# A twelve-sublayer decoder: three attention stages rebuilt in one change

**Profiler page.** The page is one execution under the profiler, slowest core; times in us unless marked ns, Lnnn a source line. Parts: engine busy times, 40 slices in busy tenths (PEclk is TensorE's granted clock), DMA queues, the critical chain, the costliest instruction groups (busy, mean ns, idle before and its releaser), DMA issues. The chain is left out here.

```text
span 1998.1 us, 27236 instructions
## 1 busy us (share of the span) xinstructions
PE 1640.5 (82%) x9029; PEld 1001.7 (50%) x9029; DVE 1299.5 (65%) x2639; ACT 1036.3 (52%) x2058; POOL 617.1 (31%) x560
## 2 busy tenths in 40 slices
PE   6967899999999787999879798884999777359924
PEld 3753466666777534565633476451222434217712
DVE  3766877676765346887466456258999477824477
ACT  2013555555554146988358276137998323324525
POOL 0404443231300005988152230025950001208610
PEclk9979999999999998999989799895555688578959
DMA  5000000000000110110144000038999300020000
GB/s 208 28 1 27 1 1 1 1 1 1 1 1 1 45 38 22 53 43 33 25 87 75 27 1 1 24 140 151 184 180 185 79 1 5 0 84 1 2 0 22
DMA packets 196794, 88.98 MB, mean 45 GB/s; under 512 B 189072, under 2 KB 190224, under 8 KB 194992
## 3 DMA queue, kind: packets, MB, share of 16 engines
q1 hardware_dynamic: 196512, 86.85, 19.1%
q10 hardware_dynamic: 144, 0.39, 0.1%
HBM read 39.44 MB, written 1.11 MB: 20 GB/s over the span
## 5 line engine op out<-in xcount | busy, mean ns | idle before, releaser
L1213 POOL TENSOR_TENSOR ss_u<-dx,b_rows 128x512 f32<-128x512 f32 x128 | 159.0, 1274 | 242.5 <-POOLq L181 226.3
L2136 ACT ACTIVATE qc_p<-qc_s,qc_bias,sq 128x1024 int16<-128x1024 f32 x128 | 154.1, 1204 | 17.5 <-DVE qc_bias L2102 6.7
L1295 DVE TENSOR_TENSOR_SCAN ss_h<-ss_decay,ss_u 128x512 f32<-128x512 f32 x128 | 146.5, 1204 | 24.4 <-PE ss_ht L1253 18.5
L932 ACT ACTIVATE gq_p<-gq_s,gq_bias,gq_rq 128x512 f32<-128x512 f32 x128 | 98.5, 773 | 119.0 <-DVE gq_bias L1002 118.9
L865 POOL TENSOR_TENSOR gq_xw<-gq_x,weights 128x512 f32<-128x512 f32 x48 | 67.8, 1413 | 297.3 <-ACT gq_x L892 296.6
L2100 DVE TENSOR_REDUCE qc_mx<-qc_s 128x1 f32<-128x1024 f32 x128 | 155.4, 1214 | 5.6 <-PE qc_s L2035 5.6
L2035 PE MATMUL qc_s<-kT,qT 64*128 64x512 bf16 x256 | 130.7, 617 | 14.3 <-ACT qc_p L2136 6.7
L1267 PE MATMUL ss_acc<-ss_hc,consts 128*128 128x512 f32 x256 | 131.0, 595 | 0.0
L800 PE MATMUL gq_s<-gq_KT,gq_QT 128*128 128x512 f32 x256 | 121.2, 596 | 3.6 <-ACT gq_p L932 3.6
L822 PE MATMUL gq_o<-gq_pT,gq_V 128*128 128x256 f32 x512 | 121.2, 379 | 1.4 <-DVE gq_pT L1036 1.4
L999 DVE TENSOR_REDUCE gq_mx<-gq_s 128x1 f32<-128x512 f32 x128 | 88.3, 691 | 43.4 <-PE gq_s L800 43.0
(11 more groups left out here) (570 smaller groups left out, 4002.0 us busy)
## 6 DMA issues: line engine op xcount, KB each, us to landing
b_rows<-b_rows SPq DMA_DIRECT2D x16, 512.0 KB, 3.6
weights<-in_weights SPq DMA_DIRECT2D x1, 6152.0 KB, 18.4
weights<-in_weights SPq DMA_DIRECT2D x1, 5248.0 KB, 16.7
weights<-in_weights SPq DMA_DIRECT2D x1, 3072.0 KB, 9.5
weights<-in_weights SPq DMA_DIRECT2D x1, 2156.0 KB, 7.4
qc_pT<-qc_p SPq DMA_TRANSPOSE x128, 3.3
weights<-in_weights SPq DMA_DIRECT2D x1, 1410.0 KB, 9.0
weights<-in_weights SPq DMA_DIRECT2D x1, 1282.0 KB, 5.6
```

The lines of the kernel that those rows point to most:

```text
L932: nc.scalar.activation(pr[c % 2][:, t, :], sc[t][:, :], ACT.Exp, bias=bias[:, c, t:t + 1], scale=rq[b % 2][:, t, u:u + 1], accum_out=sm[:, ...
L1213: nc.gpsimd.tensor_tensor(u_in[i % 3][:, :], dx[:, m, hf * HT:hf * HT + HT], rows.rows[c % 2][:, n % rows.NEACH, :], ALU.mult).then_inc(in ...
L1295: nc.vector.tensor_tensor_scan(h[group % 2][:, m, :], decay[i % 2][:].rearrange("p b t -> p (b t)"), u_in[i % 3][:, :], 0.0, ALU.mult, ALU ...
L2136: nc.scalar.activation(pi[i % R][:, :], sc[i % 3][:, :], ACT.Exp, bias=bias[:, i:i + 1], scale=sq[:, t, h:h + 1], accum_out=sm[:, i:i + 1] ...
```

**Starting point.**

| quantity | value |
|---|---|
| median of the timed runs | 1996.32 us |
| profiled execution: its time, its span | 2000.01 us, 1998.1 us |
| PE, PEld, DVE, ACT, POOL busy | 82%, 50%, 65%, 52%, 31% of the span |
| L0_attn's core, first score matmul to last output copy | 57.5 to 122.4 us |
| L1_ffn's block, its 64 units | 1143.8 to 1236 us |
| L3_xattn's core, first to last score matmul | 1807.8 to 1893.2 us |

**Task.**

```python
# L0_attn: causal linear attention, 16 heads of 16 channels, chunks of 64 tokens
kv = jnp.cumsum(jnp.einsum('bhncd,bhnce->bhnde', kc, vc), axis=2)
kv = jnp.concatenate([jnp.zeros_like(kv[:, :, :1]), kv[:, :, :-1]], axis=2)
inter = jnp.einsum('bhncd,bhnde->bhnce', qc, kv)
s = jnp.where(mask, jnp.einsum('bhncd,bhnmd->bhncm', qc, kc), 0.0)
o = inter + jnp.einsum('bhncm,bhnmd->bhncd', s, vc)
...
# L1_ffn: 16 heads of queries, one key and value per token, picked by a gate
k_shared = jnp.einsum('bth,bthd->btd', indicator, k)
v_shared = jnp.einsum('bth,bthd->btd', gating_top1, v)
att = jnp.einsum('bhqd,bkd->bhqk', q, k_shared) * (1.0 / math.sqrt(hd))
y = softmax(causal(att)) @ v_shared
...
# L3_xattn: matrix memory with exponential gates
ig, fg = x @ Wi + bi, x @ Wf + bf
D = jnp.exp(log_D - max_log_D)          # decays from cumulated log_sigmoid(fg), and ig
C = qk * D
h = (C / (jnp.maximum(abs(C.sum(-1)), exp(-max_log_D)) + EPS)) @ vh
hn = (h - mu) * jax.lax.rsqrt(var + EPS) * ln_scale
```

**Change tried.** L0_attn's core becomes `chunked_core`: the scores keep only the two diagonal 128x128 blocks of a head, and the first 128 tokens of a batch reach the later ones through a state (keys times values) made once per batch. In L1_ffn queries and keys are each split into three bf16 terms, stacked in eight groups of 16 rows, queries turned by DMA; scores become bf16 matmuls without masked keys, and odd units' transposes are copied by DVE, ahead of that turn's maxima. L3_xattn becomes one block: gates in one 48-row product, scans by halves of the tokens, three of four batches' norm inside the core's loop, and the residual and layer norm behind it.

```diff
-        causal_core(g, q1, kT, heads(v), 16, heads(o), lanes=g.lanes)
+        chunked_core(g, q1, kT, heads(v), heads(o), g.lanes)
...
+def chunked_core(g, q, kT, v, o, lanes):
...
+            def turn_keys(b):
+                if b >= 1:
+                    nc.tensor.wait_ge(stated, 2 * b)
+                for c in range(2):
+                    last = nc.tensor.transpose(pst[:, c, :], kT[:, c, b * S:b * S + P], g.ident)
+                last.then_inc(keys_turned, 1)
+            def sum_keys(b):
+                nc.tensor.wait_ge(keys_stored, b + 1)
+                for c in range(2):
+                    last = nc.tensor.matmul(pst[:, 2 + c, :], kd[:, c, :], v[:, 2 * b, 8 * c:8 * c + 8, :], start=True, stop=True)
+                last.then_inc(summed, 1)
+            def scores(u):
...
+                for t in range(2):
+                    t0 = b * S + t * P
+                    last = nc.tensor.matmul(sc[u % 3][:, t, :], kT[:, c, t0:t0 + P], qm[b % 2][:, h % 8, c, t * P:t * P + P],
+                                            start=True, stop=True)
+            def outputs(i):
...
+                nc.tensor.matmul(po[i % 2][:, P:S], state[b % 2][:, c // 2, 4 * (c % 2):4 * (c % 2) + 4, :],
+                                 q[:, c // 2, b * S + P:b * S + S], start=True, stop=False)
...
+                        nc.vector.tensor_tensor(w[u % 8][:], sc[u % 3][:], g.keep3[:, 0:3:2, :], ALU.mult).then_inc(weighted, 1)
...
 def L1_ffn(g, W, weights):
...
-                    nc.tensor.matmul(s, qT[:, h // 8, b * S + t * P:b * S + t * P + P],
-                                     km[:, h % 8, b * S:b * S + P * (t + 1)], start=True, stop=False)
+                    nc.tensor.matmul(s, qT[:, 2 * b + t, h, :], kT[:, 2 * b:2 * b + t + 1, :], start=True, stop=False)
...
+                def first_term(t):
+                    act.wait_ge(qstored, t + 1)
+                    if t >= 4:
+                        act.wait_ge(qout[t % 4], 32)
+                    nc.scalar.copy(qs[t % 4][:, :, 0:3, :], qf[t % 2][:].unsqueeze(2).to_broadcast([P, 16, 3, 16])).then_inc(qfirst, 1)
+                def second_term(t):
+                    act.wait_ge(qrest, t + 1)
+                    nc.scalar.copy(qs[t % 4][:, :, 3:6, :], qf[t % 2][:].unsqueeze(2).to_broadcast([P, 16, 3, 16])).then_inc(qsecond, 1)
...
-                    if i >= 3:
+                    if i >= 3 and i % 2 == 1:
                         u = i - 3
...
-                        nc.scalar.copy(prT[u % 8][:], pt[u % 2]).then_inc(copied, 1)
+                        nc.scalar.copy(prT[u % 8][:], pt[u % 2]).then_inc(copied_even, 1)
...
+                def third_term(t):
+                    pool.wait_ge(qsecond, t + 1)
+                    nc.gpsimd.tensor_tensor(qs[t % 4][:, :, 6:8, :], qf[t % 2][:].unsqueeze(2).to_broadcast([P, 16, 2, 16]),
+                                            qs[t % 4][:, :, 3:5, :], ALU.subtract).then_inc(qmade, 1)
...
-                for b in range(B):
-                    pool.wait_ge(kstored, 2 * b + 2)
-                    for j in range(8):
-                        nc.gpsimd.tensor_scalar(km[:, j, b * S:b * S + S], kT[:, b * S:b * S + S], g.eighth[:, j:j + 1], None,
-                                                ALU.mult).then_inc(masked, 1)
...
+                for t in range(NT):
+                    sp.wait_ge(qmade, t + 1)
+                    for c in range(2):
+                        sp.dma_start(qT[:, t, 8 * c:8 * c + 8, :], qs[t % 4][:, 8 * c:8 * c + 8].rearrange("p h j d -> p (h j d)"),
+                                     transpose=True).then_inc(qout[t % 4], 16)
...
+                def store_turned(u):
+                    dve.wait_ge(turned, u + 1)
+                    if u >= 8 and u % 4 == 1:
+                        dve.wait_ge(used, u // 4 - 1)
+                    nc.vector.tensor_copy(prT[u % 8][:], pt[u % 2]).then_inc(copied_odd, 1)
...
+                for u in range(U + 10):
+                    if u >= 5 and u % 2 == 1 and u - 4 < U:
+                        store_turned(u - 4)
                     if u < U:
                         dve.wait_ge(scored, u + 1)
...
+def L3_xattn(g, W, weights):
...
+            def gate_products(n):
+                for i in range(6):
+                    last = nc.tensor.matmul(pm[n][0:48, :], wif[:, i, :], (g.XT if i < 2 else g.CT)[:, i % 2, n * 512:n * 512 + 512],
+                                            start=(i == 0), stop=(i == 5))
+                last.then_inc(gates, 1)
...
+                gate_products(0)
+                gate_products(1)
+                turn_gates(0)
+                pe.wait_ge(gstored, 2)
+                pe.wait_ge(parts_made, 1)
+                turn_gates(1)
+                pe.wait_ge(parts_made, 2)
+                pe.wait_ge(ahead_sum, ahead.count)
+                ahead.total(pot[:].rearrange("p t h d -> p (t h d)")[:, 0:ahead.ngroups], ahead_total)
+                for i in range(U + 6):
+                    if i < U:
+                        scores(i)
...
+                gate_steps(0)
+                gate_steps(1)
...
+                    if u >= 6 and (u - 6) % 4 == 3 and u - 6 < U:
+                        finish_group((u - 6) // 4)
+                        if (u - 6) // 4 in (3, 7, 11):
+                            steps = memory_steps((u - 6) // 16)
+                    elif u < U:
+                        next(steps, None)
+                    if u in (36, 52, 68):
+                        variance_steps((u - 36) // 16)
+                invert(0, slice(0, 3))
+                result(0)
+                for _ in memory_steps(3):
+                    pass
+                result(1)
+                variance_steps(3)
+                fin.variance(0)
+                result(2)
+                invert(1, slice(3, 4))
+                result(3)
+                fin.variance(1)
+                fin.normalise(0)
+                fin.normalise(1)
...
-FUSED = {4, 5, 7, 9}
+FUSED = {4, 5, 7, 9, 10}
```

More of the change, by code:

```diff
@@ L1662, in outputs @@
                 b = i // 4
-                nc.tensor.wait_ge(copied, 4 * i + 4)
+                for parity in copied:
+                    nc.tensor.wait_ge(parity, 2 * i + 2)
                 if i == 0:
@@ L2636, in _, with mask_queries, compare, weigh @@
                 sp.wait_ge(ctx_in, 16)
+                if weights is not None:
+                    sp.wait_ge(g.weights_in, weights)
+            @block.gpsimd
+            def _(pool):
+                def mask_queries(b):
+                    if b >= 2:
+                        pool.wait_ge(scored, 16 * (b - 1))
+                    for j in range(8):
+                        nc.gpsimd.tensor_scalar(qm[b % 2][:, j], g.XT[:, :, b * S:b * S + S], g.eighth[:, j:j + 1], 0.25,
+                                                ALU.mult, ALU.mult).then_inc(q_masked, 1)
+                def compare(first, last):
+                    for i in range(first, last):
+                        ahead.compare(i, compared, made)
+                def weigh(b):
+                    pool.wait_ge(squared, b + 1)
+                    hb = h[:, 2 * b:2 * b + 2].rearrange("p t h d -> p t (h d)")
+                    nc.gpsimd.tensor_tensor(hb, hb, mid(ln, 2), ALU.mult).then_inc(ln_weighted, 1)
+                nc.gpsimd.memset(parts[:, :], 0.0).then_inc(zeroed, 1)
+                nc.gpsimd.memset(v[:, :, :, 16:17], 1.0).then_inc(ones_made, 1)
+                mask_queries(0)
+                mask_queries(1)
+                pool.wait_ge(zeroed, 3)
+                compare(0, 5)
+                mask_queries(2)
+                weigh(0)
+                mask_queries(3)
+                compare(5, 7)
+                weigh(1)
+                compare(7, 11)
+                weigh(2)
+                compare(11, ahead.count)
+                weigh(3)
+                pool.wait_ge(made, ahead.count)
@@ new lines, in outputs @@
+            def outputs(i):
+                b, c = i // 4, i % 4
+                nc.tensor.wait_ge(weighted, 4 * i + 4)
+                if i == 0:
+                    nc.tensor.wait_ge(zeroed, 3)
+                if c == 0:
+                    nc.tensor.wait_ge(v_made, 2 * b + 2)
+                if i >= 2:
+                    nc.tensor.wait_ge(out_stored, i - 1)
+                for k in range(4):
+                    nc.tensor.matmul(po[i % 2][32 * k:32 * k + 17, :], v[:, 2 * b, 4 * c + k, :],
+                                     w[(4 * i + k) % 8][:, 0:2, :].rearrange("p a b -> p (a b)"), start=True, stop=False)
+                for k in range(4):
+                    last = nc.tensor.matmul(po[i % 2][32 * k:32 * k + 17, P:S], v[:, 2 * b + 1, 4 * c + k, :],
+                                            w[(4 * i + k) % 8][:, 2, :], start=False, stop=True)
+                last.then_inc(used, 1)
@@ new lines, in turn_gates @@
+            def turn_gates(n):
+                nc.tensor.wait_ge(a_made, n + 1)
+                nc.tensor.wait_ge(fm_made, n + 1)
```

(242 more changed lines are left out.)

552 lines of the change are left out of this document (221 added, 331 removed).

**Effect.** Faster: a run takes 2.3% less time than it did.

The changed kernel takes 1950.82 us (median of four runs, 1947.48 to 1953.52) against 1996.42 us for the kernel before on the same chip: ratio 0.9769, 95% interval 0.9753 to 0.9785, 45.6 us faster. The forecast was 1940 us, with 1918 to 1964 as its range.

What follows compares the result with a forecast made beforehand. PE was taken to pace the first attention and the old shared-key core, another engine the new one; 1996.3 - 11 - 11 - 36 = 1938, leaned to 1940 us for lost hand-offs, 8 times in 10 within 1918 to 1964.

Steps and rivals of the forecast that it cites:

- the stages add up: Whole kernel: three stages change, each on its own stretch of a serial program, so their gains add to 1938 us.
- -11, -11 and -36: Net us forecast for first attention, shared-key attention and memory attention, in that order, taken from 1996.3 us.
- the shared-key core: Shared-key attention's 64 heads: bf16 terms relieve PE, another engine limits; 92 us becomes 77, so -15 us.
- the shared-key start: Shared-key attention before its first head: building the bf16 terms and turning them by DMA costs an estimated +4 us.
- the first attention (5.4): First attention, PE-paced: narrower scores save 16 us, key turns, sums and state matmuls return 5; net about -11 us.
- the memory attention's tail: After the memory core: three of four batches' norm moves into idle DVE slots, stage change and layer norm fused; -14 us.
- the gate products: Memory attention's start: one 48-wide product in place of two 16-wide ones halves 19.7 us of PE; -10 us.
- the overlap: Memory attention's start: the serial 26 us of scans and weight sums overlap with the products and each other; -12 us.
- TensorE paces the first attention: First attention: over 64 heads PE is busy 63.6 of 69 us, so PE sets the pace.
- The rival, a granted clock that stays at half in the two cores: Shared-key and memory cores: PE work doubles in price, about +25 and +75 us, near 2038; slower by over 0.3%: 0.04.
- about 73 us, or 1.13 a head: Shared-key 64 heads: DVE's 54.8 us plus an estimated 18 us of copies; 1.2 us a head with hand-offs.
- what the state gives back: First attention: per-batch key turns and sums and the 16 state matmuls cost an estimated 5 us of the saving.

**Why the prediction's range held, and which of its terms were off.**

**The outcome and its cause.** The kernel went from 1996.4 to 1950.8 us, ratio 0.9769 (0.9753 to 0.9785). The gain is the sum of three stages. With the memory attention alone put back the kernel took 1974.9 us, 24 us more; with the shared-key attention alone put back, 1967.8 us, 17 us more; what is left, about 5 us, is put down to the first attention, which no run put back alone; the traces read 5.6 us there. In the shared-key attention the main cause is that the stacked bf16 scores take TensorE off the path: its score products went from 67.9 to 31.4 us, and it was busy for 90.1 of 90.1 us and is now busy for 59.7 of 66.6. With the bf16 scores kept and the split of the copies taken back, nothing was lost (1949.6 us). In the memory attention two things carry the gain: half of TensorE's gate products are gone, which gave 9.8 us (with the products made twice the first score came 43.6 us after the sublayer before instead of 33.8), and the scans, the weight sums and the norm overlap with other work.

**Right: the stages add up, and each was read from its own stretch.** The forecast summed -11, -11 and -36 to 1938 and leaned to 1940. The range held the time. That the time did not come nearer to the range's upper end is partly luck: the kernel gained 45.6 us and not 58, and the shared-key core, which gave 8.4 us more than forecast, made up for about half of what the shared-key start (4.3 us), the first attention (5.4) and the memory attention's tail (8.0) gave less. Ahead of the memory attention's first score the forecast was nearly right in both parts: 9.8 us from the gate products where it had 10, and the 10.5 us that remain of 20.3 for the overlap where it had 12. That TensorE paces the first attention held too: with the 16 state products left out its core became 6.4 us shorter. The rival, a granted clock that stays at half in the two cores, did not come about: the two cores show 0.95 and 0.97.

**Right in direction, mis-sized: the shared-key core, -15 forecast, -23.4 measured.** The step that failed was "about 73 us, or 1.13 a head" on VectorE and 1.2 us with hand-offs. I had added an estimated 18 us of copies in full to VectorE's 54.8 us. Measured, they add 11: VectorE is busy 63.5 us with them and 52.5 with all copies on ScalarE, and a unit takes 1.05 us. The split of the copies was also not needed for it: with all copies on ScalarE and the bf16 scores kept, the kernel took 1949.6 us, no difference. That run showed on ScalarE why summed durations mislead: exponentials of 374 and 477 ns and a copy of 479 ns, as recorded in the kernel before, add up to 1.33 us but go through every 1.03 us when they stand ready behind each other, an overlap of (1.33 - 1.03)/3 = 0.10 us per instruction. The Trainium skill, ScalarE: Activation LUTs, section "What ACT_TABLE_LOAD costs", says that back-to-back ACTIVATEs overlap by about 93 ns; this run agrees, with 0.10 us over two ACTIVATEs and a copy.

**Mis-sized: the start of the shared-key attention, +4 forecast, +8.3 measured.** I had counted the work of building the terms, not the loop through its buffers. ScalarE stores a query tile, GpSimd takes its remainder and only then makes the third term of the tile before, and ScalarE's next store waits for that: 3.2 us a tile. With four buffers in place of two a tile took 2.5 us and the first maximum came 31.1 us after the first key product, not 35.0. By the trace the loop is thus 3.9 of the 8.3 us, close to the whole of what the forecast missed.

**Mis-sized: the first attention, -11 forecast, -5.6 measured.** The core became 5.2 us shorter, from 61.8 to 56.6 us between its first and last score; in all six traces with the whole new core it is 56.6 to 56.8. The term that was too small is what the state gives back, 5 us by my estimate. With the 16 state products left out the core took 50.2 us, so they alone cost 6.4 us, 0.40 us each; key turns and sums add an estimated 2.7 us (four batches of 0.22 + 0.45 us, by the spacing of their neighbours in the trace). 5.2 + 6.4 + 2.7 = 14.3 us is then what the narrower products saved, where I had 16 for the scores. Not all of it is theirs: each head's first output product also shrank from 256 to 128 columns, which the forecast left out, and a group of four heads takes 0.34 us there and not 0.44, an estimated 1.6 us in 16 groups. That leaves the scores about 12.7 us.

**Wrong: the tail of the memory attention, -14 forecast, -6.0 measured.** I had said that three of four batches move into the core's idle VectorE slots. Only the first half of the norm moves. The timeline of DVE behind the last output copy (start us, us, line, operands) shows what stays:

```profile
1855.48 0.75 DVE L2820 RECIPROCAL mc_var<-mc_var 128x96 f32<-128x96 f32 x1 [0.79 <-ACT mc_var L2719]
1856.26 0.69 DVE L2825 TENSOR_TENSOR mc_ctok<-mc_ctok,mc_var 128x512 f32<-128x512 f32 x1
1857.06 1.68 DVE L2826 TENSOR_TENSOR Y<-X,mc_ctok 128x512 f32<-128x512 f32 x1
1858.78 0.75 DVE L368 BATCH_NORM_STATS2 stats<-Y 128x6 f32<-128x256 f32 x2
...
1869.01 0.69 DVE L2825 TENSOR_TENSOR mc_ctok<-mc_ctok,mc_var 128x512 f32<-128x512 f32 x1
1869.81 0.69 DVE L2826 TENSOR_TENSOR Y<-X,mc_ctok 128x512 f32<-128x512 f32 x1
1870.53 0.75 DVE L368 BATCH_NORM_STATS2 stats<-Y 128x6 f32<-128x256 f32 x2
...
1876.18 0.18 DVE L3486 RECIPROCAL fi_mv<-fi_mv 128x4 f32<-128x4 f32 x1 [2.78 <-ACT fi_mv L3479]
```

The square roots wait until the last exponential, so the scaling, the residual and the statistics of all four batches (0.69 + 0.69 + 0.75 us each, but 1.68 us for the first residual; 9.5 us in all) stand behind the core, with all of the fourth batch's norm; the second half's last reciprocal also waits 2.78 us for a square root that ScalarE takes only after it has stored the first half's transposes. DVE is busy 18.4 us there, against 27.2 before. That is read from the trace; no run moved the square roots.

**Missed: the last sublayer, +2.2 us, with its code unchanged.** Behind the fused block it took 67.6 us (67.5 to 67.6 in all six traces that have that block), and 65.4 with the memory attention put back, as before the change. The windows of its start, in the changed kernel and then before (the eighth number is the granted clock):

```profile
1892.00:1896.00 4.00, 3.31 (x8) 1.05 (x8) 0.23 (x1) 1.66 (x2) 0.00 (x0) 0.59 0.00 0
1896.00:1900.00 4.00, 1.90 (x8) 0.70 (x8) 3.35 (x8) 2.26 (x4) 0.00 (x0) 1.00 0.00 0
1900.00:1904.00 4.00, 2.09 (x12) 1.27 (x13) 3.82 (x8) 2.07 (x2) 0.00 (x0) 0.76 0.01 4
1904.00:1908.00 4.00, 2.27 (x12) 0.82 (x11) 2.91 (x6) 2.32 (x3) 0.00 (x0) 0.81 0.00 0
```

```profile
1944.60:1948.60 4.00, 2.80 (x7) 1.04 (x8) 3.34 (x8) 1.61 (x3) 0.00 (x0) 0.50 0.00 0
1948.60:1952.60 4.00, 2.27 (x16) 1.05 (x15) 3.79 (x9) 2.70 (x4) 0.00 (x0) 0.98 0.01 2
1952.60:1956.60 4.00, 2.27 (x21) 1.54 (x20) 3.79 (x9) 3.16 (x4) 0.00 (x0) 1.00 0.03 6
```

After the change the clock reaches 2.4 GHz earlier, at 1896 us, and falls back towards 1.2 GHz within the next 8 us, in which PE is busy only half of the time; before, PE is busy as little, but the clock rises once and stays. Counted from their first VectorE instruction the two traces run alike for 20 us, then the changed kernel falls 1.3 us behind, where four pairs of products of 512 columns follow each other every 0.85 us and not every 0.43. It keeps that distance for 20 us and loses 1.1 us more at the sublayer's last 16 products, in a second fall of the clock: 0.57 from 1936 to 1940 us, against 1.00 from 1984.6 to 1988.6 before; 0.2 us come back in the last stores. Those products on PE (start us, us), after and then before:

```profile
1937.27 3.08 PE L2937 MATMUL f_y<-wdn,f_hT 128*128 128x256 bf16 x16
```

```profile
1984.20 1.04 PE L2839 MATMUL f_y<-wdn,f_hT 128*128 128x256 bf16 x8
1985.47 1.05 PE L2839 MATMUL f_y<-wdn,f_hT 128*128 128x256 bf16 x8 [0.23 <-ACT f_hT L2872]
```

All six traces with the fused block show both falls, the two without it neither. The products that take longer stand at the lower clock, so the 2.2 us go with the clock; why it falls there, no run shows, for none held it fixed.

**What to carry to other kernels.**

When one engine sets the pace and its work is cut, the new pace is not the next engine's summed durations: here ScalarE's instructions, ready back to back, took 0.10 us less each than their records, and VectorE's copies added 0.34 us each where their records read 0.55. The busy time of a window counts such overlaps once and is the better start. Count what moves by dependency and not by batch: work behind a late square root stays in the tail however early its inputs are. A start-up chain over two engines and two buffers costs its whole loop per tile, which the busy times of either engine don't show.

**What the runs showed of the hardware.**

- ScalarE's records stretch when its instructions stand ready behind each other: the same 128x384 copy reads 479 ns in the kernel before and 638 ns with all copies on a full ScalarE. The three records of a unit then add up to 1.80 us while a unit takes 1.03 us, so the longer mean is overlap and not a slower instruction.
- A 128-column f32 state product behind products with 16-column weights costs 0.40 us, measured by leaving 16 of them out, where score products of the same shape, two passes each, follow each other every 0.25 us in the timeline.
- The granted clock rose and fell again within 12 us in a stretch where PE is busy half of the time, at 1896 to 1908 us (1.00, then 0.76 and 0.81); in the kernel before, PE as little busy, it stayed at 0.98 to 1.00.
